# A two-layer hybrid block on one core: the sorted table filled at the start, the tile table in one piece, the last shared adds behind other work, the opening of attention in another order

## The edit

**Fill.** `blank_ends` goes, and with it 8 loads of a register and 8 DMAs of SyncE in each layer, the row `blank_start` of the tile table, and one tile of each region (which now holds 32 tiles, not 33). In its place `clear_sorted` writes zeros over the whole table once, right behind the loads of the experts: one DMA of 33,792 rows of 520 bytes (17.57 MB) in 1408 pieces of 24 rows (12,480 bytes), out of `v_wide`, which GpSimd has set to zero. The first send of layer 0 waits for it.

**Tile table.** `tile_experts` and `tile_bases` now follow `find_place` of the last pair directly, in step 4; before, they stood in step 5, behind the add of pair 4, with the products of pair 5 between them. `row_expert` of three tiles and `blank_table` move from step 6 to step 5, ahead of the add of pair 5.

**Last shared adds.** In layer 0 the add of pair 7 moves behind the first two `att_in`; TensorE's first projection, which writes the bank that holds it, now waits for it. In layer 1 the first two results are added between the two products of pair 7, five more behind the second product, then comes the add of pair 7, then the eighth result.

**Attention's opening.** The second sequence is transposed into the other half of bank 0, so that its transpose does not wait for v of the first; on ScalarE the normalisation of the second sequence moves ahead of the features of the first.

```diff
-REGION = (TILES + 1) * P
-FIRST = (E - 1) * P
-LAST_BLANK = E
-SORTED = (E - 1) * REGION + (TILES + LAST_BLANK) * P
+REGION = TILES * P
 ROW = D + 2
-BLANK_N = 2 * ROW
+BLANK_ROWS = 24
+SORTED = -(-((E - 1) * REGION + RT * P) // (BLANK_ROWS * P)) * BLANK_ROWS * P
...
-        def blank_ends(sp, m):
-
-            sp.wait_ge(e_tiles, tabled_to("blank_start", m))
-            for e in range(E):
...
+        def clear_sorted(sp):
+
+            n = BLANK_ROWS * ROW
+            blank = v_wide[:].rearrange("p r t c -> p (r t c)")[:, 0:n]
+            flat = sorted_rows.rearrange("r d -> (r d)").rearrange("(p a c) -> p a c", p=P, c=n)
+            sp.dma_start(flat, blank.unsqueeze(1).to_broadcast([P, SORTED // (BLANK_ROWS * P), n])
+                         ).then_inc(sorted_cleared, 16)
...
         def routed_io(sp, m):
-            blank_ends(sp, m)
             sp.wait_ge(e_tiles, tabled_to("tile_base", m))
             sp.wait_ge(e_sent, 16 * TILES * (m + 1))
-            sp.wait_ge(blanked, 16 * E * (m + 1))
...
                 if k == 0 and m == 0:
+                    pool.wait_ge(sorted_cleared, 16)
                     pool.wait_ge(tokens_numbered, 1)
...
+        def turned_in(b):
+
+            return bank[0][:, L:2 * L] if b == 1 else bank[0]
...
             def att_turn(i, r):
-                wait(pe, a_v, 2 * i + r)
-                norm_turn(pe, ln_a, 2 * i + r, bank[0])
+                b = 2 * i + r
+                if b != 1:
+                    wait(pe, a_v, b)
+                norm_turn(pe, ln_a, b, turned_in(b))
...
                 pe.wait_ge(ln_a.copied, b + 1)
+                if b == 0:
+                    pe.wait_ge(e_added, PAIRS)
...
+            att_apply(0, 0)
+            att_normed(0, 0)
+            att_apply(0, 1)
+            att_features(0, 0)
+            att_normed(0, 1)
+            att_v(0, 0)
+            att_features(0, 1)
+            att_v(0, 1)
...
                 one_step([(-1, shared_first(m, add_shared))], n)
-                if n == PAIRS - GATE_AHEAD:
-                    tile_experts()
                 one_step([(GATE_AHEAD, choose), (0, shared_first(m, gate_up(0))), (0, shared_first(m, gate_up(1))),
                           (APPLY_AHEAD, apply_kept), (GATE_AHEAD, find_place)], n)
+                if n == PAIRS - GATE_AHEAD - 1:
+                    tile_experts()
+                    tile_bases()
                 if n == PAIRS - GATE_AHEAD:
-                    tile_bases()
-                if n == PAIRS - GATE_AHEAD + 1:
                     for tile in range(WEIGHT_BUFS):
                         row_expert(tile)
                     blank_table()
...
+            for k in range(PAIRS - SHARED_LATER[1], PAIRS - 1):
+                gate_up(0)(k)
+                gate_up(1)(k)
+                add_second(k)
+            gate_up(0)(PAIRS - 1)
+            add_results(0, 2)
+            gate_up(1)(PAIRS - 1)
+            add_results(2, PAIRS - 1)
+            add_second(PAIRS - 1)
+            add_results(PAIRS - 1, PAIRS)
```

More of the change, by code:

```diff
@@ L125, in shape_constants @@
     c["tie_rank"] = np.tile(E - np.arange(E), (P, 1)) * 1.0
[L126 to L127 removed]
+    c["region_share"] = np.tile(REGION // P * np.arange(E), (P, 1)) * 1.0
+    c["region_start"] = np.tile(REGION * np.arange(E), (P, 1)) * 1.0
     c["tile_starts"] = np.tile(P * np.arange(RT), (P, 1)) * 1.0
@@ L356, in hybrid_block @@
         place = sb("place", [P, TILES], I32)
-        zeros = sb("zeros", [P, BLANK_N])[:]
+        zeros = sb("zeros", [P, L])[:]
         n_tok = sb("n_tok", [P, E])
         n_tiles = sb("n_tiles", [P, E])
-        blank_start = sb("blank_start", [P, E], I32)
         tile_ends = sb("tile_ends", [P, E])
@@ L625, in _ @@
             sp.wait_ge(const_made, CONSTS)
+            clear_sorted(sp)
             routed_io(sp, 0)
@@ L1334, in att_normed @@
                 wait(act, a_vproj, b)
-                copy(act, normed_t[:, 0:L], bank[0][:, 0:L]).then_inc(ln_a.copied, 1)
+                copy(act, normed_t[:, 0:L], turned_in(b)[:, 0:L]).then_inc(ln_a.copied, 1)
             def att_apply(i, r):
@@ L1411, in _ @@
                             (2, att_scores_copy(1)), (2, att_k), (4, att_features), (4, att_v),
-                            (0, beside({13: first_keep, 14: third_keep}, 2))], B, 2, {13: silu_table})
+                            (0, beside({13: first_keep, 14: third_keep}, 2))], B, 2, {13: silu_table}, first=-2)
             score(1)
@@ L1469, in find_place @@
                 routed_step("place_f", k, dve.tensor_reduce(place_f[:], r_a[:], AX.X, ALU.add))
-                routed_step("place", k, dve.tensor_scalar(place[:, k * PAIR:(k + 1) * PAIR], place_f[:], float(FIRST), None,
-                                                          ALU.add))
+                routed_step("place", k, dve.tensor_copy(place[:, k * PAIR:(k + 1) * PAIR], place_f[:]))
             def tabled_step(step, ins):
@@ L1750, in _ @@
             row_tiles()
+            for k in range(PAIRS - SHARED_LATER[0], PAIRS):
+                gate_up(0)(k)
+                gate_up(1)(k)
+                if k < PAIRS - 1:
+                    add_shared(k)
             def att_in(i, r):
@@ L1849, in _ @@
                             (1, att_divide), (0, beside({14: second_choice}, 2)), (2, att_mask(1)),
-                            (0, beside({12: first_applies, 14: second_place}, 2))], B, 2)
+                            (0, beside({12: first_applies, 14: second_place}, 2))], B, 2, {-3: last_shared_add})
             apply_kept(4)
@@ L1854, in _, with add_results @@
             row_tiles()
-            for k in range(PAIRS):
-                add_routed(dve, 1, k * PAIR, PAIR)
+            def add_results(first, last):
+                for k in range(first, last):
+                    add_routed(dve, 1, k * PAIR, PAIR)
+            for k in range(PAIRS - SHARED_LATER[1], PAIRS - 1):
+                gate_up(0)(k)
+                gate_up(1)(k)
+                add_second(k)
[5 more added lines that the diff above has]
+            add_results(PAIRS - 1, PAIRS)
 THIRDS = (1, 2, 0)
```

26 lines of the change are left out of this document (10 added, 16 removed).

## The program it belongs to

```python
x = x + conv_a(layernorm(x))      # gated long convolution, by a Fourier transform
x = x + ffn(layernorm(x))
x = x + attention_b(layernorm(x)) # causal linear attention, 16 heads of 8
x = x + ffn(layernorm(x))

def ffn(x):                       # 8 experts, one of them per token, and a shared one
    logits = x @ gate_w
    top_id, score = argmax(logits), sigmoid(max(logits))
    xs = x * score
    routed = (silu(xs @ rt_gate[top_id]) * (xs @ rt_up[top_id])) @ rt_down[top_id]
    return routed + (silu(x @ sh_gate) * (x @ sh_up)) @ sh_down
```

## Where the time went without the edit

| | |
|---|---|
| three runs | 547.33, 550.12 and 550.10 us, median 550.1 |
| profiled execution | 548.79 us, of which the span from first to last instruction is 547.1 |
| TensorE (PE) busy | 469.4 us, 86% of the span |
| VectorE (DVE) busy | 379.8 us, 69% |
| GpSimd (POOL) busy | 326.4 us, 60% |
| ScalarE (ACT) busy | 241.2 us, 44% |
| mean granted TensorE clock | 0.945 of full speed |

### Its profile

How to read it: one execution, slowest core, us unless ns; L and a number is a source line. 1 busy time by engine, 2 the same in 40 slices (tenths; PEclk the granted TensorE clock), 3 DMA queues, 4 the chain that set the end, 5 groups by cost and what they waited for, 6 DMA issues and landing times. The chain is left out here.

```text
span 547.1 us, 14273 instructions
## 1 busy us (share of the span) xinstructions
PE 469.4 (86%) x4428; PEld 360.7 (66%) x4428; DVE 379.8 (69%) x1226; ACT 241.2 (44%) x639; POOL 326.4 (60%) x442
## 2 busy tenths in 40 slices
PE   3989999897991999996799999999778991999991
PEld 1768778774650999974466666666455651999971
DVE  6698999697763577743778778777585763677744
ACT  3643454022320455542766766766432320555530
POOL 4554776367760366651798898898557760466640
PEclk9999999998996899998899999999798996999996
DMA  8900000001112233315000000000001122233228
GB/s 277 323 24 1 2 2 0 1 12 50 51 56 81 67 90 89 90 40 153 1 2 3 2 3 2 3 2 3 1 18 45 56 63 73 80 84 90 80 75 268
DMA packets 35831, 32.29 MB, mean 59 GB/s; under 512 B 4426, under 2 KB 31179, under 8 KB 35630
## 3 DMA queue, kind: packets, MB, share of 16 engines
q1 hardware_dynamic: 30480, 20.50, 13.1%
q0 software_dynamic: 4544, 9.38, 5.2%
q10 hardware_dynamic: 734, 1.50, 0.8%
HBM read 17.90 MB, written 13.47 MB: 57 GB/s over the span
## 5 line engine op out<-in xcount | busy, mean ns | idle before, releaser
L661 POOL DMA_INDIRECT routed<-row_out,row_token x78 | 74.7, 958 | 85.8 <-DVE row_token L1576 58.6
L774 PE MATMUL bank<-row_in_t,row_weights 128*128 128x128 f32 x624 | 88.3, 287 | 1.7 <-issue 1.7
L774 PEld LDWEIGHTS bank<-row_in_t,row_weights 128*128 128x128 f32 x624 | 79.8, 200 | 4.0 <-issue 3.0
L649 POOL DMA_INDIRECT sorted_rows<-rows,place x64 | 62.6, 978 | 27.6 <-issue 15.0
L774 PE MATMUL bank<-wide,weights_sb 128*128 128x512 f32 x128 | 61.1, 614 | 0.4 <-DVE residual L1813 0.4
L1229 ACT ACTIVATE row_silu<-bank 128x256 f32<-128x256 f32 x78 | 30.0, 385 | 52.2 <-PE bank L774 52.2
L1184 ACT ACTIVATE wide<-bank 128x512 f32<-128x512 f32 x56 | 30.6, 592 | 43.2 <-PE bank L784 26.6
L1554 DVE TENSOR_TENSOR row_act<-row_silu,bank 128x256 f32<-128x256 f32 x78 | 32.8, 420 | 23.7 <-ACT row_silu L1229 15.1
L774 PE MATMUL bank<-experts,row_act 128*128 x312 | 49.1, 281 | 0.0
L1205 ACT ACTIVATE silu_sh<-bank 128x512 f32<-128x512 f32 x32 | 19.1, 597 | 64.6 <-PE bank L774 64.6
L1562 DVE TENSOR_SCALAR row_weights<-experts 128x512 f32 x78 | 34.0, 436 | 16.4 <-issue 13.2
(11 more groups left out here) (180 smaller groups left out, 1050.9 us busy)
## 6 DMA issues: line engine op xcount, KB each, us to landing
row_in<-sorted_rows SPq DMA_DIRECT2D x78, 65.0 KB
rows<-routed SPq DMA_DIRECT2D x8, 256.0 KB, 4.7
scores_odd<-routed SPq DMA_DIRECT2D x8, 256.0 KB, 5.4
out<-residual SPq DMA_DIRECT2D x8, 256.0 KB, 3.6
routed<-row_out,row_token POOLq DMA_INDIRECT x78
sorted_rows<-zeros SPq DMA_DIRECT2D x2, 520.0 KB, 4.1
tables_sb<-tables SPq DMA_DIRECT2D x1, 1024.0 KB, 9.4
experts<-rt_gate SPq DMA_DIRECT2D x1, 1024.0 KB, 18.6
```

Source lines behind the costliest of these rows:

```text
L649: pool.indirect_dma_start(sorted_rows, bass.IndirectOffsetOnAxis(ap=place[:, t:t + 1].bitcast(U32), axis=0), rows[:, t, :], None).then_inc ...
L661: pool.indirect_dma_start(routed, bass.IndirectOffsetOnAxis(ap=row_token[:, r:r + 1].bitcast(U32), axis=0), row_out[:, r, :], None).then_i ...
L774: return pe.matmul(out_, lhsT, rhs, start=start, stop=stop, **kw)
```

## On the chip

Faster: a run takes 3.5% less time than it did.

The changed kernel takes 530.05 us (median of four runs, 528.29 to 533.24), the kernel before beside it 550.11. The ratio is 0.965, with an interval of 0.960 to 0.970: 20 us, or 3.5% by the ratio, where 533 us was forecast. The profiled execution took 529.56 us with a span of 527.8, 19.3 us less than before, at a mean granted clock of 0.964 where it was 0.945.

The account below looks back on a forecast made before the run. TensorE was busy for 86% of the span, so gains lay where it idles, chiefly handoffs waiting for the last blank. 12.2 + 1.5 + 2.1 + 0.5 = 16.3 us off 548.8 gave 532.5, forecast median 533, range 527.5 to 538.5.

Parts of the forecast that it names:

- Handoffs: Last send to first routed tile, both layers: without blanks and with an early table, 6.1 us less each, 12.2 together.
- VectorE's chain of 11.7 us: In the handoff, VectorE's work from last place to first transpose: 11.7 us with gaps, ready last, 2 us behind the sends.
- The second rival: In the handoffs, VectorE's table holds up the sends for all its 4.1 us; 4 us lost, 537 us; chance 0.12.
- I had allowed 0.8 us: Sends beside VectorE's table slip 0.2 us each, so all four land 0.8 us later, still ahead of VectorE.
- my signs of being wrong: SyncE waiting for sends, a longer convolution, GpSimd waiting for the fill, or tiles slower than one in 1.5 us.
- Ramp and clock: First transpose to first expert product: 5.7 us in both layers, 1.5 us less in layer 0; clock expected to fall again.
- Attention: 2.1 us forecast: Attention's opening: VectorE starts the first sequence 1.9 us earlier; lasting gain 2.1 us, the middle of 1.2 and 3.0.
- my lower bound of 1.2: Attention's opening: the first feature comes at 257.9 instead of 259.10, 1.2 us, the least gain expected to last.
- End: Results' load and stores at the kernel's end: earlier stores close a DMA gap of 0.5 us; bounds 0 and 1.5.
- Cost 0: The 17.57 MB fill beside the convolution: hidden, costs nothing, lands at 82 us at 322 GB/s.
- The slower rival: Fill not over at layer 0's first send, delaying all one to one; gain gone below 163 GB/s; chance 0.04.
- the first rival: Clock stays up in both ramps and attention keeps its 3.0 us: 529 us; chance 0.16.

Follow-up runs that it names:

- the two table kernels: Changed kernel with the tile table back in its old places, 536.38 us; kernel before with the table alone moved early and blanks kept, 548.28 us.
- the one with the late `dump`: Changed kernel with blank_table, the rest of the tile table, behind the scaling of the first two tiles in both layers: 532.45 us.
- the three kept busy: Changed kernel with unread TensorE products: 6 per handoff and 4 ahead of attention, 534.86 us; 3 and 2, 530.18; 3 in handoffs alone, 530.09.

## Review

### Why the prediction was right

**Handoffs: right in kind, 2.1 us too small.** That the last blank was waited for and VectorE would come last is shown by the two table kernels and by the one with the late `dump`. I had 6.1 us per layer and it was 7.0 and 7.2. The term that was mis-sized is VectorE's chain of 11.7 us from the end of the place, which was 10.8 (157.89 to 168.67). I had added up durations as listed; operations that stand back to back start 0.61 us apart where 0.69 is listed (162.02, 162.63), the two products took 1.19 and not 1.5 without a wait for `silu_sh` between them, and weights and rest of the table 3.8 (163.82 to 167.60) and not 4.2, most of it because nothing is idle ahead of the first weights now, where the kernel before had 0.35 us.

**Sends.** The second rival's mechanism is not there: the fourth send starts 4.47 us behind the place (157.72, 162.19), before 4.45, and all are in at 164.47. I had allowed 0.8 us. Of my signs of being wrong one is there all the same, a wait of SyncE for the sends. It was a bad sign: in the forecast, too, SyncE had to wait until they were in, and what tells the rivals apart is only whether VectorE comes later, and it does. The one send of 1.19 us stands third as before. With the early table and the blanks two of the four took 1.18 and 1.19; with the late table, whose first part ran beside the second and third sends, all four took 0.95 or 0.96. By the rule of the Trainium skill that I weighed ("SBUF — State Buffer", section "SBUF: two separate sides"), the whole 4.1 us of table could have come on top, if its operations run in a two-port mode. No trace shows whether they do, and the sends show no such stop.

**Ramp and clock.** I took 1.5 us in layer 0 and nothing in layer 1; first transpose to the last group of expert products gave 2.0 and 0.7. The ramps alone, from first transpose to first expert product, are 5.3 and 4.1 us where I had 5.7 for both: 1.9 and 1.6 us less than before, of which layer 1 has kept 0.7 at the last group. That the clock would fall again was right in layer 0 and wrong in layer 1 in the profiled execution. Over the seven kernels with this handoff and idle TensorE (2.3 to 3.2 us in layer 0, 2.0 to 3.1 in layer 1) it fell in layer 0's ramp in all seven, in layer 1's in four; in the fill by single rows, which has this gap in layer 1 alone (2.97 us), it stayed up; in the three kept busy, it fell in neither. So idle time ahead of the ramp is what brings it down, but at 2 to 3 us of it the same gap goes either way.

**Attention: 2.1 us forecast, 2.2 read, and less sure than that looks.** The 1.9 us at the first transpose are shown (4.10 to 2.16, and 4.11 with the add first). What lasts to the third output is mixed with the clock: eight executions with the very opening of the changed kernel read five times 35.2, then 36.4, 37.5 and 37.5 us, a mean of 35.9; the old opening 37.4 and 36.6. Against the mean of these two, 37.0, that is 1.1 us for the edit, just under my lower bound of 1.2. Like against like it is more: where the lower clock is one piece of some 10 us around the first projections, as in the kernel before (254.9 to 265.2) and the changed one (244.5 to 254.8), the old opening has 37.4, four executions of the new one 35.2, and that with only the add moved 35.5, so 2.2 us, of which the add has 1.9. There is one such execution of the old opening, so this is likely and not shown.

**End.** 0.5 forecast, 0.4 read, which the scatter of 15.5 to 16.7 us among the kernels swallows.

**Fill.** Cost 0 was right, shown by the double fill. It landed at 72.6, earlier than the 75 to 90 that I gave, at 424 GB/s and not 322. It did not start at 27.4, as I had read: the loads of the experts still move bytes in the window from 28 to 29, and 17.57 MB at 424 GB/s take 41.4 us, which puts the start near 31 (an estimate). The slower rival was real in kind: with pieces of one row the rate is 164 GB/s, beside the 163 that I had worked out as the point where the gain is eaten up; with the later start the fill lands at 139.1 and not 135.2, and the kernel is as slow as before. Its price of one to one is shown, too.

**Sum.** 16.3 forecast, 19.3 in the profiled execution, 20 by the medians: inside the range, 3 us from the forecast. 2.1 of the 3 are the handoffs, 1.2 the ramps; 0.4 came at the start, -0.6 in attention's rest, both of a size that traces of one stretch differ by without any edit. The 530.05 lies nearer to the 529 of the first rival than to my 533, but that rival's mechanism is only half there: the clock stayed up in one ramp of two, and two thirds of the difference is VectorE's chain, which it had as I had it.

### What to carry to other kernels

Where an engine's queue of small DMAs has to wait for a result before it can clean up behind it, ask whether all of it can be cleaned ahead of time: 17.6 MB written beside a stage that leaves the DMA engines alone cost nothing, while 1 MB a layer on the path cost 5.4 to 5.7 us each time. One fill serves both layers here, since in layer 1 a tile finds behind its last token either zeros or rows of layer 0, and `dump` sends both where nobody reads. The size of a piece decides whether that holds: work out the rate at which it lands too late. When such a wait goes, the next chain decides what is won, so move what it holds into its own waits in the same step; and before work is put behind the first tile, look for what stands in front of the second tile's work on the engine that is to be fed.

### What the hardware showed that I had not expected

Writes out of SBUF by size of a piece, all 16 engines full: 12,480 bytes 424 GB/s, 2080 bytes 381, 520 bytes 164. A piece of 520 bytes took 51 ns of an engine here. The Trainium skill ("DMA: Bandwidth & Descriptors", section "Specifications") gives about 358 GB/s as the limit of HBM for a core (half of 716 for two), 435 for the ports of SBUF, and 512 bytes as the least size for full rate. This kernel runs on one core. The measured 424 is over the first and within the second, and pieces of 520 bytes are far from full rate in this case, so on size the measurement decides.

The first send of one and the same convolution left at 118.3 to 118.9 us in six traces and at 120.7 to 121.1 in seven. In the window from 104 to 105 the granted clock is 1.00 in all six early ones and 0.50 to 0.57 in all seven late ones. The one trace left out is that of the fill in single rows, whose first send waits for the fill. That difference of 2.4 us is larger than most of the terms above, and no edit touches the convolution; what decides between the two is not shown.
